# One-hot comparisons of an edge batch: four instructions with a column operand in place of one with a broadcast

### Which function is being tuned?

```python
feat = (h @ W).reshape(N, H, D)
el = jnp.einsum('nhd,hd->nh', feat, attn_l)
er = jnp.einsum('nhd,hd->nh', feat, attn_r)
e = jax.nn.leaky_relu(el[src] + er[dst], 0.2)
ex = jnp.exp(e - emax[dst])
denom = segment_sum(ex, dst)
rst = segment_sum(feat[src] * (ex / denom[dst])[..., None], dst)
```

### What does the change do?

The comparison of a batch, one instruction over four tiles with both operands broadcast, becomes four instructions. Each compares `iota` with one column of the destinations, given as a per-partition scalar, and writes one tile of `S`; the last one signals.

```diff
 def one_hots(n, ring):
     columns = dstt[:, ds(n * SB, SB), :].rearrange("p s u -> p (s u)")
-    dve.tensor_tensor(S[:, ring, :, :], iota[:, :].unsqueeze(1).to_broadcast([128, BATCH, P]),
-                      columns.unsqueeze(2).to_broadcast([128, BATCH, P]), ALU.is_equal
-                      ).then_inc(s_S, 1)
+    for j in range(BATCH):
+        last = dve.tensor_scalar(S[:, ring, j, :], iota[:, :], columns[:, j:j + 1], None, ALU.is_equal)
+    last.then_inc(s_S, 1)
```

### What does the profiler show before the change?

The page is one execution under the profiler, slowest core; times in us unless marked ns, Lnnn a source line. Parts: engine busy times, 40 slices in busy tenths (PEclk is TensorE's granted clock), DMA queues, the critical chain, the costliest instruction groups (busy, mean ns, idle before and its releaser), DMA issues.

```text
span 3247.9 us, 71663 instructions
## 1 busy us (share of the span) xinstructions
PE 2898.9 (89%) x20469; PEld 2401.0 (74%) x20470; DVE 2233.1 (69%) x5634; ACT 1436.4 (44%) x4276; POOL 2162.0 (67%) x2230
## 2 busy tenths in 40 slices
PE   4458888888999999999999999999985999999999
PEld 2346665656777778777877777777764999999998
DVE  4247777766777777777777777777655767767776
ACT  2122222222434434343443434434324777877776
POOL 1037777777777777777777777777775565565562
PEclk8679999998999999999999999999987999999999
DMA  4445544444444444444444444444431111101100
GB/s 142 132 138 146 134 120 144 134 115 110 111 112 112 116 114 113 115 110 113 113 113 116 111 115 115 114 115 112 110 105 46 32 32 38 35 28 38 38 29 19
DMA packets 177163, 317.14 MB, mean 98 GB/s; under 512 B 37592, under 2 KB 121624, under 8 KB 177113
## 3 DMA queue, kind: packets, MB, share of 16 engines
q0 software_dynamic: 82848, 229.85, 26.3%
q1 hardware_dynamic: 81405, 73.75, 7.7%
q10 hardware_dynamic: 12860, 12.90, 1.3%
HBM read 284.27 MB, written 32.10 MB: 97 GB/s over the span
## 4 chain that ended last, share of the span: by engine, by line
PE 43%; POOL 18%; issue 14%; DMA 11%; DVE 9%; ACT 3%; SPq 1%; DVEq 1%; POOLq 0%; ACTq 0%
POOL G L565 17%; PE bank L1588 11%; PE bank L1774 8%; DMA G<-feat_d,idx 6%; PE bank L1558 4%; PE bank L1796 4%; PE bank L1545 3%; PE bank L1689 3%; PE bank L1682 3%; DMA xn_d<-xn 2%; DVE G L1110 2%; DVE hs L1399 2%; ACT hs L869 1%; PE bank L1613 1%; ACT hid L869 1%
## 5 line engine op out<-in xcount | busy, mean ns | idle before, releaser
L565 POOL DMA_INDIRECT G<-feat_d,idx x1712 | 1712.9, 1001 | 534.8 <-issue 477.2
L1588 PE MATMUL bank<-G,S 128*125 128x260 f32 x3424 | 874.0, 398 | 21.9 <-DVE acc L1083 20.8
L1588 PEld LDWEIGHTS bank<-G,S 128*125 128x125 f32 x3424 | 628.0, 194 | 194.3 <-issue 58.0
L689 ACT ACTIVATE ST<-bank 125x512 bf16<-125x512 f32 x428 | 255.4, 597 | 965.2 <-PE bank L1545 964.6
L1110 DVE TENSOR_TENSOR G<-G,bank 128x1024 f32<-128x1024 f32 x428 | 520.6, 1216 | 43.1 <-ACT bank L697 33.3
L1558 PEld LDWEIGHTS bank<-nodep,ST 125*128 125x128 bf16 x5136 | 272.0, 97 | 326.0 <-issue 248.6
L1558 PE MATMUL bank<-nodep,ST 125*128 x5136 | 340.5, 170 | 153.8 <-DVE G L1110 137.2
L1083 DVE TENSOR_TENSOR acc<-bank,acc 125x260 f32 x858 | 366.8, 427 | 161.2 <-PE bank L1588 106.3
L1399 DVE TENSOR_TENSOR hs<-hid,hs 128x500 fp32r<-128x500 f32 x300 | 244.1, 818 | 189.3 <-ACT hs L869 186.2
L1097 DVE TENSOR_TENSOR arg<-G,bank 128x16 f32<-128x16 f32 x428 | 72.4, 169 | 370.6 <-DMA G<-feat_d,idx 349.5
L1545 PE MATMUL bank<-ident,S 128*125 128x128 f32 x1712 | 306.6, 303 | 6.3 <-DVE S L1069 6.3
(11 more groups left out here) (219 smaller groups left out, 4693.6 us busy)
## 6 DMA issues: line engine op xcount, KB each, us to landing
G<-feat_d,idx POOLq DMA_INDIRECT x1712
xm<-xT_d SPq DMA_DIRECT2D x100, 125.0 KB
feat_d<-fe ACTq DMA_DIRECT2D x10, 634.8 KB
xin<-in_x SPq DMA_DIRECT2D x10, 625.0 KB
xn_d<-xn SPq DMA_DIRECT2D x10, 625.0 KB
xT_d<-xT ACTq DMA_DIRECT2D x10, 625.0 KB, 8.7
xr<-xn_d SPq DMA_DIRECT2D x50, 125.0 KB
base_d<-ob SPq DMA_DIRECT2D x50, 125.0 KB
```

What stands on the lines that cost most here:

```text
L565: pool.indirect_dma_start(G[:, j, :], None, feat_d, bass.IndirectOffsetOnAxis(ap=idx[:, j:j + 1], axis=0)).then_inc(s_g[bt], 16)
L1588: done = pe.matmul(bank[2 + q][0:P, 0:ROW], S[:, bt, j, :], G[:, bt * BATCH + j, :], start=(u == 0), stop=(u == PAIR - 1))
```

### How long did it take before?

| | |
|---|---|
| time, median of 3 | 3250.64 us (3249.56 to 3251.95) |
| profiled execution: time, span | 3249.86 us, 3247.9 us |
| PE busy | 2898.9 us (89%) |
| DVE (VectorE) busy | 2233.1 us (69%), 5634 instructions |
| POOL (GpSimd) busy | 2162.0 us (67%) |
| ACT (ScalarE) busy | 1436.4 us (44%) |
| chain that ended last | PE 43%, POOL 18%, issue 14%, DMA 11%, DVE 9%, ACT 3% |

### What was expected?

The prediction took GpSimd's gathers to bound the edge loop. VectorE's extra 85 us, a third of it felt (28 us) and most of that absorbed, left about 10 us of slowdown: 3260 us, between 3236 and 3305.

### Did it help?

Change in run time: -2.5%.

| | before | after |
|---|---|---|
| time, median | 3250.1 us (3243.37 to 3251.95) | 3168.45 us (3167.43 to 3171.61) |
| ratio to before | | 0.9754 (95% interval 0.9737 to 0.9771) |
| profiled execution: time, span | 3249.86 us, 3247.9 us | 3168.89 us, 3167.0 us |
| DVE busy | 2233.1 us | 2332.9 us |
| POOL busy | 2162.0 us | 2076.0 us |

The kernel became 82 us faster, while VectorE became 100 us busier. GpSimd, whose program is unchanged, shed 86 us. The costliest groups of each kernel's page show where: the gathers. Columns: busy us, mean ns of one | idle us before them and what ended it. First before, then after.

What follows compares the result with a forecast made beforehand.

Steps and rivals of the forecast that it cites:

- the price of the hold: Edge loop: time gathers lose under the long comparison; not counted in 3260 us, only 17 us named as a possibility.
- way to the other side: Edge-loop gathers: four short comparisons may stretch them less, 10 ns each, 17 us over 1712 gathers, giving 3235 us; faster 0.2.
- GpSimd sets the pace, 4 x 1.25 us per batch: Edge loop: four gathers per batch, each 0.95 us plus 0.30 us of issue, mainly set the time.
- floor of 5.0 us: Edge loop: GpSimd's four gathers with issue take 5.0 us per batch, against 5.26 us seen.
- VectorE's block grows by about 0.2 us, 85 us in sum: VectorE's comparisons per batch: four of 0.28 us replace one of 0.686 us, 85 us more over 428 batches.
- Some 10 us of that reach the end: Edge loop: a third of VectorE's 85 us is 28 us; GpSimd's floor takes most back, about 10 us left.

### Why the kernel became faster, and where the prediction went wrong

The main cause of the outcome: before the change, VectorE's comparison of 500 elements with two tensors in SBUF (0.686 us) made gathers of GpSimd wait for its end, and the gathers set the pace of the edge loop. It stretched 220 of the 1712 gathers, 81 us in sum, of 94 us that all stretches came to (mean 1001 ns, undisturbed 946). After it the mean is 949 ns, the gathers take 88 us less, and the kernel is 82 us faster (3250.1 to 3168.45 us). With the comparison replaced in its place by an equally long instruction (0.668 us) that reads one tensor, the kernel took 3161.52 us against 3248.93, gathers at 949 ns: neither length nor place holds the gathers. With four short comparisons of the same output, those with two tensors held gathers for 14.2 us in sum, those with one tensor and a column for 2.5 us: it is the second tensor operand. Some 9 of the 88 us are not explained by the comparison: other VectorE instructions, mainly others with two tensors, stretched gathers by 13 us in sum before and by 4 us after, since they met fewer of them. Why they met fewer is open.

The prediction was 3260 us, in a range of 3236 to 3305, and leaned to slower. The step that failed is the price of the hold: the forecast put it at nothing, and named 17 us for it only as a way to the other side, where the gathers took 88 us less, 79 of them at the comparison itself (81 us of waiting before, 2.5 after). Point by point:

- *GpSimd sets the pace, 4 x 1.25 us per batch.* Right, and more strictly than said. With the comparison left out altogether the kernel took 3159.45 us, 9 us below the changed one, with gathers at 948 ns. The prediction had a floor of 5.0 us and batches of 5.26 us, and left the 0.26 us between them without a cause. Most of it was stretch: 4 x 0.055 us = 0.22 us. The gathers' mean of 1001 ns stood in the page, beside single gathers of 0.95 us.
- *VectorE's block grows by about 0.2 us, 85 us in sum.* Right in kind, somewhat small: the four short comparisons take 310 ns each by the page (estimated 0.28 us) and cost 113 us more in sum.
- *Some 10 us of that reach the end.* The nearest measurement fits. The equally placed instruction of 0.668 us gave 3161.52 us, the four comparisons 3168.45 us; the 7 us between them are within the two intervals. The limit of this showed when 0.67 us more per batch were added: 3303.37 us, 135 us slower, with gathers at 948 ns and GpSimd waiting 166 us for sums. Between these two the limit lies, and a sum that takes VectorE for free fails beyond it.
- *The way to the other side: the long comparison may stretch gathers, worth 10 ns per gather, 17 us.* The mechanism was right, and this is the term that was left out of the sum, mis-sized, and decided the sign. It measured 52 ns per gather (1001 less 949), 88 us. One case was read, 1.25 us against 0.94, without asking how many there were. A wait to the end of a 0.686 us instruction, up to 0.5 us, hit about one gather in eight: 220 of the 1712, by 0.37 us on average, 81 us. Even the 3235 us that the prediction named for this way lay just outside its own range.

Why short ones with two tensors hold so little: a gather waits for the end of one instruction at most, and that is short, 0.28 us, of which the first 0.18 us or so don't hold (the long comparison held only gathers that began 0.05 us or more behind it, and a gather is held only at about 0.13 us after its start). The estimate is a wait of 0.1 us, the longest measured was 0.12. Four short comparisons with two tensors each still left a stretch of 21 us in all (mean 958 ns) and took 3180.59 us, 12 us above the changed kernel. So 71 us of the gain come with the splitting and some 12 us with the column operand.

The Trainium skill, page "SBUF — State Buffer", section "Who interferes with whom", says that a VectorE instruction with two SBUF inputs contends with a GpSimd instruction that reads SBUF, its second input coming through an interface that both share, while a reduction never does. The traces agree on both: a mean of 1001 ns per gather with the two-tensor comparison, 949 ns with the reduction of the same length. The Trainium skill, same page, section "SBUF: two separate sides", also says that the one that begins first gets the shared ports for its whole instruction and the other fully blocks. The traces agree that it is a wait: a gather that was behind the comparison ended 0.82 us after it, in all of the 209 cases in which the comparison began over 0.052 us ahead of the gather and ran on over 0.14 us into it, within 0.02 us, and a comparison that had to wait for a gather took up to 0.754 us in place of 0.68. They differ on "the whole instruction": the comparison lost at most 0.075 us to a gather of 0.946 us. What a gather reads at 0.13 us no run here shows.

### What carries over to other kernels?

Where GpSimd's indirect DMAs set the pace, compare the mean of one with its shortest and median, and multiply the difference by the count: that is the size of all that holds them, and it can be had before any change (here 94 us, 81 of them from one instruction). Then look at which VectorE instructions run at the start of the long ones. Give long VectorE instructions one tensor in SBUF and a column, or split them, as long as VectorE's own loop has room; where it has none, the hold doesn't show in the time (3301.47 us with it, 3303.37 us without, when VectorE had 0.67 us more to do per batch). A column operand isn't free of every hold: in the kernel without comparisons, an instruction of 0.4 us with one tensor and two columns stretched 32 gathers, by 0.13 us at most.

### What did the runs show of the hardware that was not expected?

- A gather behind a two-tensor instruction of VectorE isn't slowed in proportion, it waits: it ended 0.82 us after the end of the comparison, whether that stretched it by 0.01 or by 0.5 us.
- The wait goes both ways. The 54 comparisons with a gather that began between 0.025 us before them and 0.045 us behind them, and wasn't stretched, took 0.689 to 0.754 us; all others took 0.670 to 0.682.
- The messages' multiplication, at 1.21 us the longest instruction of VectorE, reads one operand from PSUM and did not stretch a gather: 253 gathers of before ran under it at 0.1 to 0.2 us after their start, with a mean stretch under 1 ns (45 ns at most).
- Neighbouring two-tensor instructions don't join into one hold: gathers under the block of four waited 0.12 us at most, though the block lasted 0.88 us.
